# Splitting GpSimd's pair products and low parts of the first eight heads into four instructions each

## The diff under test

The wide product of half a head (four blocks of `c_cols`) and the low part of half a head are made by four instructions of one block each, one after the other, where the head's number is below 8; later heads keep one instruction. The semaphore is raised by the last of the four. The narrow product (L779 before) stays one instruction. Nothing else moves.

```diff
--- before.py
+++ after.py
@@ -64,6 +64,8 @@
 
 EARLY = 2
 BANKS = 3
+
+SHORT = 8
 
 
 
@@ -773,17 +775,22 @@
                     wait(pool, pairs_lo, head * 2)
                     pool.wait_ge(c_cols_ready, head * 2 + 2)
                 g = slice(4 * n, 4 * n + 4)
-                first = c_cols[:, g, 0:HALF]
-                pool.tensor_tensor(pair32[:, g, 0:4 * HALF].rearrange("p g (d c) -> p g d c", d=4),
-                                   spread(first, 0, 4), spread(first, 8, 4), ALU.mult).then_inc(pairs_ready, 1)
+                for start in range(4 * n, 4 * n + 4, 1 if head < SHORT else 4):
+                    part = slice(start, start + (1 if head < SHORT else 4))
+                    first = c_cols[:, part, 0:HALF]
+                    product = pool.tensor_tensor(pair32[:, part, 0:4 * HALF].rearrange("p g (d c) -> p g d c", d=4),
+                                                 spread(first, 0, 4), spread(first, 8, 4), ALU.mult)
+                product.then_inc(pairs_ready, 1)
                 pool.tensor_tensor(pair32[:, g, 4 * HALF:PAIRS], c_cols[:, g, 0:32], c_cols[:, g, 32:64],
                                    ALU.mult).then_inc(pairs_ready, 1)
 
             def pairs_low(head, n):
                 pool.wait_ge(pairs_hi, head * 2 + n + 1)
-                g = slice(4 * n, 4 * n + 4)
-                pool.tensor_tensor(pair_lo[:, head % 2, g, :], pair32[:, g, :], pair_hi[:, head % 2, g, :],
-                                   ALU.subtract).then_inc(pairs_lo, 1)
+                for start in range(4 * n, 4 * n + 4, 1 if head < SHORT else 4):
+                    g = slice(start, start + (1 if head < SHORT else 4))
+                    low = pool.tensor_tensor(pair_lo[:, head % 2, g, :], pair32[:, g, :], pair_hi[:, head % 2, g, :],
+                                             ALU.subtract)
+                low.then_inc(pairs_lo, 1)
 
             def q_scalars(head):
 
```

## The program it belongs to

```python
# 16 batches, 256 channels, 512 positions; 32 heads of 8 channels
kv  = einsum('bhil,bhjl->bijhl', ctx, ctx)            # all pairs of a head's channels
y   = causal_convolution(kv, taps[h]) + kv * D[h]     # along the 512 positions
att = einsum('bijhl,bhil->bjhl', y, layernorm(x))
x   = x + tanh(g_xattn) * att
n   = layernorm(x)
h   = silu(n @ w_gate.T) * (n @ w_up.T)               # 4-bit weights with scales, inner size 1408
y   = h @ w_down.T
x   = x + tanh(g_ffn) * y / rms(y)
```

## Where the time went without the edit

| | before |
|---|---|
| measured, median of 3 (range) | 985.85 us (985.54 to 988.5) |
| the profiled execution: its own time, span | 984.12 us, 982.3 us |
| PE busy | 879.5 us (90%) |
| DVE busy | 627.6 us (64%) |
| ACT busy | 668.9 us (68%) |
| POOL busy | 512.9 us (52%), 584 instructions |
| L777 (wide product) | 64 instructions, 144.1 us, mean 2251 ns |
| L785 (low part) | 64 instructions, 151.9 us, mean 2389 ns |

### Profiler output for the unedited kernel

The page is one execution under the profiler, slowest core; times in us unless marked ns, Lnnn a source line. Parts: engine busy times, 40 slices in busy tenths (PEclk is TensorE's granted clock), DMA queues, the critical chain, the costliest instruction groups (busy, mean ns, idle before and its releaser), DMA issues.

```text
span 982.3 us, 14685 instructions
## 1 busy us (share of the span) xinstructions
PE 879.5 (90%) x5218; PEld 516.2 (53%) x5218; DVE 627.6 (64%) x1233; ACT 668.9 (68%) x1188; POOL 512.9 (52%) x584
## 2 busy tenths in 40 slices
PE   3856767899899899999999999999999999999997
PEld 2744545666555555555555555555555555543343
DVE  7886978777766775676675666666767766621110
ACT  3236747777777877777777877777777777677840
POOL 6445527666655655555665665555566665222221
PEclk9978879999999999999999999999999999999999
DMA  5105011111101111111111101111111100000001
GB/s 170 34 12 103 18 33 33 33 45 48 44 30 41 33 36 41 44 44 44 43 44 44 36 24 33 40 44 44 43 43 44 44 22 12 12 11 11 22 11 43
DMA packets 25976, 38.18 MB, mean 39 GB/s; under 512 B 3312, under 2 KB 13168, under 8 KB 25776
## 3 DMA queue, kind: packets, MB, share of 16 engines
q1 hardware_dynamic: 24896, 35.06, 12.7%
q10 hardware_dynamic: 1008, 2.20, 0.7%
HBM read 28.76 MB, written 8.49 MB: 38 GB/s over the span
## 4 chain that ended last, share of the span: by engine, by line
PE 72%; DVE 11%; ACT 10%; issue 4%; POOL 3%; DMA 1%; ACTq 0%; POOLq 0%; DVEq 0%
PE conv L492 19%; PE gate_up L513 13%; PE gate_up L515 12%; PE y_sum L543 6%; PE y_sum L542 6%; PE y_sum L541 6%; ACT pair_hi L640 3%; PE turn_a L438 3%; ACT gate_up L672 2%; PE turn_b L438 2%; DVE o_cols L929 2%; ACT q_rows L617 2%; DVE z L910 1%; DVE z L913 1%; POOL pair L777 1%
## 5 line engine op out<-in xcount | busy, mean ns | idle before, releaser
L672 ACT ACTIVATE gate_up<-gate_up,step_scale 128x512 f32<-128x512 f32 (+1 forms) x594 | 356.6, 616 | 180.5 <-PE gate_up L515 178.9
L513 PE MATMUL gate_up<-xn_cols,w_gu 128*128 128x512 f16 (+1 forms) x792 | 283.1, 360 | 44.1 <-ACT gate_up L672 24.6
L515 PE MATMUL gate_up<-xn_cols,w_gu 128*128 128x512 f16 (+1 forms) x792 | 282.1, 359 | 0.0
L492 PE MATMUL conv<-pair_hi,t_in 128*128 128x288 f16 x1232 | 256.6, 291 | 15.4 <-DVE z L918 11.5
L777 POOL TENSOR_TENSOR pair<-c_cols 128x1024 f32<-128x1024 f32 x64 | 144.1, 2251 | 101.1 <-ACT c_cols L624 101.0
L929 DVE TENSOR_REDUCE o_cols<-z 128x128 f32<-128x1280 f32 x120 | 178.1, 1484 | 5.1
L492 PEld LDWEIGHTS conv<-pair_hi,t_in 128*128 128x128 f16 x1232 | 121.1, 99 | 88.7 <-DVE z L918 21.6
L962 DVE SCALAR_TENSOR_TENSOR silu_g<-gate_up,step_scale,silu_g 128x512 f32<-128x512 f32 (+1 forms) x99 | 68.1, 688 | 146.5 <-PE gate_up L515 146.4
L785 POOL TENSOR_TENSOR pair_lo<-pair,pair_hi 128x1152 f16<-128x1152 f32 x64 | 151.9, 2389 | 0.2 <-ACT pair_hi L640 0.2
L513 PEld LDWEIGHTS gate_up<-xn_cols,w_gu 128*128 128x128 f16 x792 | 77.9, 98 | 134.7 <-ACT gate_up L672 61.2
L910 DVE TENSOR_TENSOR z<-conv,q_cols 128x512 f32<-128x512 f32 x124 | 85.4, 689 | 91.4 <-PE conv L492 91.0
(11 more groups left out here) (141 smaller groups left out, 1183.9 us busy)
## 6 DMA issues: line engine op xcount, KB each, us to landing
c_in<-ctx SPq DMA_DIRECT2D x64, 128.0 KB
t_in<-toeplitz_taps SPq DMA_DIRECT2D x32, 256.0 KB, 3.2
out<-x SPq DMA_DIRECT2D x64, 128.0 KB
x_in<-x SPq DMA_DIRECT2D x62, 128.0 KB
h_odd<-dn_rows SPq DMA_DIRECT2D x4, 320.0 KB, 7.2
packed_gu<-gu_packed ACTq DMA_DIRECT2D x1, 1152.0 KB, 6.8
h_even<-dn_packed ACTq DMA_DIRECT2D x1, 384.0 KB, 7.3
x_in<-x ACTq DMA_DIRECT2D x2, 128.0 KB
```

The source lines that it names most:

```text
L492: mm = pe.matmul(conv_home(head, n)[:, half, 0:PAIRS], w, m[:, head % 2, 2 * b + half, :], start=(b == 0 and part == 0 and m is pair_hi), ...
L513: pe.matmul(bank, w, xn_cols[:, g % 2, 0, k, columns(g)], start=(k == 0), stop=False, skip_group_check=(k > 0))
L515: mm = pe.matmul(bank, w, xn_cols[:, g % 2, 1, k, columns(g)], start=False, stop=True, skip_group_check=(k > 0))
L672: act.activation(bank, bank, ACT.Copy, scale=step_scale[:, k, up * IC + u:up * IC + u + 1]).then_inc(step_scaled, 1)
```

## Timing with the edit

Change in run time: +0.49%.

The changed kernel took 990.54 us (median of 8 runs, 989.73 to 991.94) against 986.24 us before (median of 8, 984.36 to 988.64): 4.3 us slower by the medians. The ratio on record is 1.0049, with a 95% interval of 1.0036 to 1.0062; it is an estimate of its own and not the quotient of the two medians (1.0044). The forecast was 987.5 us, "within 0.3%".

The account below looks back on a forecast made before the run. No engine alone bounds the first 200 us; PE waits in turn for GpSimd, VectorE and ScalarE. 1.5 + 0.5 + 1.9 + 0.5 - 1.4 - 0.9 - 0.5 = +1.6 us on 985.85: 987.5 us, range 983 to 991.

Parts of the forecast that it names:

- The fixed cost of an instruction: On GpSimd, about 0.19 us per instruction whatever its size; three more per product or low part cost about 0.5 us.
- The first head: Two products and one low part before the first convolution: +1.5 us, and +0.5 us for VectorE's integer work between pieces.
- The heads behind the first: Costs of 1.9 us (sixth head) and 0.5 us (three others), against VectorE gains of 1.4, 0.9 and 0.5 us.
- The gain on VectorE: Shorter waits of VectorE for GpSimd's pieces: 1.4 us off L1122, 0.9 us off L1153, 0.5 us inside the weights' unpacking.
- the second such place: VectorE's scaling L1153, 1.77 us for a few columns, to lose 0.9 us; the unpacking of weights to win 0.5 us.
- The sixth head: The chain of waits goes through both products and both low parts there, so splitting them costs +1.9 us.
- The other heads: Three other heads of the stretch bound by PE add perhaps 0.5 us together.
- The strongest way out: VectorE's wait ends with the first piece, unpacking runs on: 1.5 us back at some four places, 981.5 us; faster: 0.22.

## Looking back

### Why the prediction was wrong

The main cause: the split wide products finish later, and ScalarE, which works in order, waits for them ahead of work that TensorE needs. With only the wide products of all eight heads split, the kernel lost 4.7 us, as much as the full change with its 4.3 us; with only the low parts of heads 1 to 7 (all split heads but the first) split it lost nothing (ratio 0.9996, 0.9983 to 1.0009). The products of heads 1 to 7 cost 3.4 us. At four places the stretch in which the next head's products are made is longer, by 0.43, 0.76, 0.23 and 0.81 us, 2.2 us in all (the first as read in two traces whose clock stayed at 1.00 there). Once ScalarE's rounding, and the low part behind it, stood two ticks later in the lists, none of the four was longer, and the split products cost 1.1 us.

- **The fixed cost of an instruction: right.** Forecast 0.5 us for three more instructions; four pieces took 2.69 us against 2.25 us for one, 0.44 us. The 16 us of added GpSimd work were 15.9 us.
- **The first head: right in kind, too small.** The forecast was 1.5 us for the pieces and 0.5 us for VectorE's work between them. The first convolution starts 2.6 us later (19.95 to 22.51 us). With the unpacking of weights moved away from these pieces it was 1.29 us. So the pieces cost 1.3 us, and what slips in between them costs 1.3 us, not 0.5. With this head alone split the kernel took 988.19 us against 986.1.
- **The heads behind the first: the step that failed.** The forecast gave them 2.4 us of cost (1.9 for the sixth, 0.5 for three others) and 2.8 us of gain on VectorE, so 0.4 us won in all. With these heads split and the first left whole, the kernel took 989.34 us against 986.1, 3.2 us longer (ratio 1.0022, 1.0008 to 1.0037). The gain was put too high, and the waits of ScalarE were not in the sum; the next four points take the terms one by one.
- **The gain on VectorE: two thirds of it did not come.** The forecast took 1.4 us off the multiplication into `step_scale` that had stretched to 2.34 us. It fell to 0.80 us, but the next three instructions rose from 0.21, 0.15 and 0.42 us to 0.76, 0.71 and 0.92 us, and the sequence took 3.11 us against 3.06. At the second such place the forecast was 0.9 us for the scaling and 0.5 us inside the unpacking. The scaling won more, 1.4 us, but the unpacking behind it lost 0.5 us (from 5.67 to 6.20 us), so 0.9 us came of 1.4. The prediction said of the unpacking that each instruction meets the next piece, and did not apply it to the instructions before it. The Trainium skill, "SBUF — State Buffer", section "SBUF: two separate sides", says that GpSimd and certain instructions of VectorE (those in a two-port mode, or with two inputs in SBUF) take a shared pair of ports as an exclusive lock, for the whole instruction. The trace agrees with the lock (2.49 us beside a long GpSimd instruction, 0.43 us alone), and shows what follows from it: short instructions shorten each wait and multiply the waits.
- **The sixth head: right place, wrong way out.** The forecast charged 1.9 us for both products and both low parts, because the chain before ran through all four. The step was 0.76 us: with the split, the chain leaves GpSimd at the second product, and the low parts are no longer on it.
- **The other heads: too small, and the wait was not seen.** The forecast gave "perhaps 0.5 us together" to three other heads. It counted GpSimd's time on the chain and did not ask who waits in order for the product. ScalarE's waits for a product between 60 and 230 us rose from 1.1 to 3.7 us with the products of heads 1 to 7 split. At the products of the fourth, seventh and eighth head the stretch is 0.43, 0.23 and 0.81 us longer, 1.5 us in all. At the fourth head's products it is TensorE's idle time that grew, from 1.80 to 2.23 us.
- **The start: put at nothing.** With heads 1 to 7 split the lag is 1.1 us when the second head's weighing starts, and with the products split and the rounding later 0.9 us. The forecast had no cost there. Executions differ by more in this part: with the first head whole in both, the first quarter started 0.14 us earlier than before in one kernel and 2.09 us later in another. So only the 1.1 us that the split products still cost with the rounding later supports it.
- **The strongest way out**, faster at 981.5 us by letting the unpacking run on after the first piece, came in part and did not help. Beside the first head's products VectorE's unpacking took 5.8 us instead of 7.9 us (its second instruction 0.56 instead of 2.34 us), but there GpSimd's pieces, slowed in turn, were what the first convolution waited for. At the later place the unpacking took 0.5 us longer.

What stays open: the first head's cost is 2.1 us by medians with an interval from none to 2.9 us, so the split of the 4.3 us between the first head and the others is not exact. When the clock falls is open too. The kernel before ran a stretch of 5.67 us at a clock of 0.74 that the changed kernel ran at 1.00, and the changed kernel another one at half clock for 3 us that the kernel before ran in full. Such stretches move from kernel to kernel, and no run fixed them. Why heads 1 to 7 with both kinds split (3.2 us) cost no more than with products alone (3.4 us) fits low parts that cost nothing, but the difference is within the intervals.

### What to carry to other kernels

Before an instruction off the critical path is cut into pieces, look up who waits for its end in an in-order list, and what stands behind that wait; 0.4 us more of each product on GpSimd held TensorE up by 0.2 to 0.8 us through ScalarE, at four places. Cutting a long instruction that blocks another engine shortens the first wait there, but if several blocked instructions follow each other, each can pay one piece: here one place won nothing and another 0.9 us, and the pieced engine is slowed as well. A consumer's place in an in-order list can matter more than the producer's length: rounding and low part two ticks later were worth 24.8 us here, with the same instructions. Before a step between two traces is explained, compare the granted clock of the stretch in both, and in a third kernel that lacks the change.

### What the runs showed of the hardware

- Four wide pieces that took 2.69 us beside VectorE's weighing took 3.65 us beside VectorE's integer work, and VectorE's instructions of 0.42 to 0.44 us took 0.81 to 0.93 us beside pieces (60 to 62.7 us after). Beside one long GpSimd instruction such an instruction of VectorE took 2.34 to 2.49 us. So whether VectorE gains depends on how many of its instructions had a long wait before: the first unpacking won 2.1 us, the later one lost 0.5 us.
- The same work behind the same idle time of TensorE was granted either level of the clock. After 1.80 us of idle time the stretch behind it ran at 1.00 in three kernels and at 0.50 for 3 us in two; after 2.23 us, at 1.00 in two kernels and at 0.50 or 0.51 in two. The lower level made the stretch of 8.17 us 9.84 us long, and that of 8.60 us 10.27 us: 1.7 us either way.
- Executions of one and the same kernel before lay between 983.69 and 989.13 us (31 runs on one chip); their mean granted clocks lay between 0.982 and 0.972, the longest ones at the low end.
